# A graph-attention layer: each gather of a group of four starts on a step of its own of TensorE, in place of one start condition for the group

## The edit

Before, only the first gather of a group waits, for `z_ready` (the add) of four groups back. After, the constant `AHEAD` is gone and each of the four gathers of group g waits for a step of its own of PE: the first for half of the products of group g-2 (a new semaphore, raised behind the second of the four tiles), the second for all products of group g-2, the third for the edges of group g turned, the fourth for the one-hots of group g turned. The first two groups of the first window do not wait. `wait_apart` is a wait followed by the increment of a semaphore that nobody waits for.

```diff
@@ semaphores
+        z_half = sem("z_half")
         z_ps = sem("z_ps")
@@ def gathers(w, b):
                 for g, (a, n) in enumerate(GROUPS):
-                    if not isinstance(w, int) or at(w, g) > AHEAD:
-                        wait_apart(pool, z_ready, at(w, g) - AHEAD, past_pool)
+                    started = not isinstance(w, int) or w > 0
                     for t in range(a, a + n):
+                        if started or g >= 2:
+                            if t == a:
+                                wait_apart(pool, z_half, at(w, g) - 2, past_pool)
+                            elif t == a + 1:
+                                wait_apart(pool, z_ps, at(w, g) - 2, past_pool)
+                            elif t == a + 2:
+                                wait_apart(pool, edgeT_ps, at(w, g), past_pool)
+                            else:
+                                wait_apart(pool, onehotT_ps, at(w, g), past_pool)
                         nc.gpsimd.indirect_dma_start(
@@ def products(w, b, k, g):
                     mm = nc.tensor.matmul(ps_z[q][:, j, :], onehotT[:, q, j, :], xr_buf[:, b, :],
                                           start=False, stop=True)
+                    if j == n // 2 - 1:
+                        mm.then_inc(z_half, 1)
                 mm.then_inc(z_ps, 1)
```

More of the change, by code:

```diff
@@ L40 @@
 PREP = 6
-AHEAD = 4
 SEG_A, SEG_B, SEG_C = 3, 3, 5
```

## What the kernel has to compute

```python
sent   = einsum(nodes[senders], Ws_k) + Ws_b            # a gather of rows, one for each edge
e_att  = sent + einsum(edges, We_k) + We_b
recv   = einsum(nodes[receivers], Wr_k) + Wr_b
logits = einsum('ehd,do->eho', mish(e_att + recv), attn_w) + attn_b
w      = exp(logits - segment_max(logits, receivers)[receivers])
w      = w / segment_sum(w, receivers)[receivers]
out_nodes = segment_sum((w * e_att).reshape(E, 128), receivers)
return layernorm(x + out_nodes)
```

## The kernel as it stood

| | before |
|---|---|
| time, median of 3 runs | 2189.95 us (2189.39 to 2190.38) |
| time of the profiled execution | 2187.55 us |
| its span | 2185.6 us |
| mean granted TensorE clock | 0.944 |
| PE busy | 1637.8 us (75%) |
| DVE busy | 2026.5 us (93%) |
| ACT busy | 1633.8 us (75%) |
| POOL busy | 1568.1 us (72%) |
| DVE in the chain that ended last | 67% |
| adds by DVE of gathered rows, first and last start | 74.3 and 2149.5 us |

### Profiler output for the unedited kernel

The page is one execution under the profiler, slowest core; times in us unless marked ns, Lnnn a source line. Parts: engine busy times, 40 slices in busy tenths (PEclk is TensorE's granted clock), DMA queues, the critical chain, the costliest instruction groups (busy, mean ns, idle before and its releaser), DMA issues.

```text
span 2185.6 us, 45477 instructions
## 1 busy us (share of the span) xinstructions
PE 1637.8 (75%) x13618; PEld 1534.2 (70%) x13618; DVE 2026.5 (93%) x4348; ACT 1633.8 (75%) x2717; POOL 1568.1 (72%) x1640
## 2 busy tenths in 40 slices
PE   5677787787777777787777787777777777777775
PEld 5566776776767767676767676767676767667775
DVE  3789999999999999999999999999999999999997
ACT  1677877877777877877877877777877877877873
POOL 0677777777777777777777777777777777777771
PEclk9899999999998999999999999999999999999998
DMA  6533343343343343343343343343343343343330
GB/s 184 193 93 97 98 138 96 98 137 96 96 138 95 97 138 95 97 138 95 97 138 95 98 136 96 95 138 96 98 135 96 96 138 96 98 136 94 99 96 16
DMA packets 107468, 240.30 MB, mean 110 GB/s; under 512 B 46429, under 2 KB 73300, under 8 KB 100412
## 3 DMA queue, kind: packets, MB, share of 16 engines
q0 software_dynamic: 52224, 107.06, 18.4%
q1 hardware_dynamic: 53074, 132.41, 17.2%
q10 hardware_dynamic: 2142, 0.49, 0.1%
HBM read 230.09 MB, written 9.74 MB: 110 GB/s over the span
## 4 chain that ended last, share of the span: by engine, by line
DVE 67%; issue 15%; PE 13%; DVEq 2%; ACTq 1%; DMA 1%; POOL 1%; ACT 0%; SPq 0%; POOLq 0%
DVE onehot L1083 10%; DVE tbuf L1118 10%; DVE Z L1094 10%; DVE tbuf L1109 9%; DVE Z L1185 8%; DVE tbuf L1102 6%; PE ps_sum L803 4%; DVE logit L1124 4%; PE ps_z L791 3%; PE ps_z L792 2%; DVE item_run L1148 2%; PE ps_onehotT L777 1%; PE ps_z L739 1%; DVE run_max L1135 1%; DVE item_pen L1145 1%
## 5 line engine op out<-in xcount | busy, mean ns | idle before, releaser
L703 POOL DMA_INDIRECT gath<-xs_table,src_i x1632 | 1567.2, 960 | 569.4 <-issue 472.5
L791 PE MATMUL ps_z<-we_sb,edgeT 128*128 128x128 f32 x3264 | 681.5, 293 | 9.1 <-DMA xr_buf<-xr_table 9.1
L792 PE MATMUL ps_z<-xr_buf,onehotT 128*128 128x128 f32 x3264 | 672.3, 290 | 0.0
L791 PEld LDWEIGHTS ps_z<-we_sb,edgeT 128*128 128x128 f32 x3264 | 534.2, 206 | 11.4 <-issue 9.2
L777 PE MATMUL ps_onehotT<-ident_half,onehot 128*128 128x128 bf16 x1632 | 166.6, 227 | 495.4 <-DVE onehot L1083 494.7
L792 PEld LDWEIGHTS ps_z<-xr_buf,onehotT 128*128 128x128 f32 x3264 | 535.9, 206 | 0.0
L777 PEld LDWEIGHTS ps_onehotT<-ident_half,onehot 128*128 128x128 bf16 x1632 | 98.8, 100 | 581.0 <-DVE onehot L1083 580.4
L803 PE MATMUL ps_sum<-Z,onehot 128*128 128x132 f32 x3264 | 471.2, 293 | 7.7 <-DVE att L1204 4.5
L803 PEld LDWEIGHTS ps_sum<-Z,onehot 128*128 128x128 f32 x3264 | 418.4, 200 | 8.3 <-DVE att L1204 4.6
L902 ACT ACTIVATE tbuf<-tbuf 128x512 f32<-128x512 f32 x408 | 257.3, 631 | 185.0 <-DVE tbuf L1102 181.1
L895 ACT CAST onehotT<-ps_onehotT 128x512 f32<-128x512 bf16 x408 | 238.4, 584 | 132.0 <-PE ps_onehotT L777 126.0
(11 more groups left out here) (107 smaller groups left out, 1100.5 us busy)
## 6 DMA issues: line engine op xcount, KB each, us to landing
edge_buf<-in_edge_attr_dram SPq DMA_DIRECT2D x51, 2048.0 KB
gath<-xs_table,src_i POOLq DMA_INDIRECT x1632, 2.5
xr_buf<-xr_table SPq DMA_DIRECT2D x51, 64.0 KB
xr_in<-xr_table SPq DMA_DIRECT2D x51, 64.0 KB
x_in<-in_x_dram SPq DMA_DIRECT2D x51, 64.0 KB
out_dram<-y_out SPq DMA_DIRECT2D x51, 64.0 KB
xs_table<-onehot SPq DMA_DIRECT2D x2, 896.0 KB
xr_table<-Z SPq DMA_DIRECT2D x1, 1568.0 KB
```

Of the source, the lines that this page charges most:

```text
L703: nc.gpsimd.indirect_dma_start(gath[:, b, t, :], None, xs_dram, bass.IndirectOffsetOnAxis(ap=src_i[:, b, t:t + 1], axis=0))\
L791: nc.tensor.matmul(ps_z[q][:, j, :], edgeT[:, q, j, :], we_sb[:, :], start=True, stop=False)
L792: mm = nc.tensor.matmul(ps_z[q][:, j, :], onehotT[:, q, j, :], xr_buf[:, b, :], start=False, stop=True)
```

## Measured

The edit cost 4.4% of the run time.

The kernel after takes 2286.06 us (2279.67 to 2290.52) beside 2189.41 us for the kernel before in the same comparison, a ratio of 1.044 (95% interval 1.043 to 1.045). The forecast was 2182 us.

What follows compares the result with a forecast made beforehand. The prediction took DVE to bound the main stage (busy 2026.5 of 2185.6 us), with POOL close behind at about 2040 us. Saving 8 us at the clamp gave 2190 - 8 = 2182 us, range 2168 to 2203 us.

Steps and rivals of the forecast that it cites:

- that the lead covers the landing: At the add of gathered rows: 9 us from turned one-hots to add covers gathers landing 2.5 us after issue; DVE seldom waits.
- POOL's arrears: On POOL's gathers: POOL falls behind by one or two us in the short groups, which the 9 us cover.
- The other side that was named: Strongest way to a slower kernel, by clamp phase or late POOL: about 2210 us; slower by over 0.2%, chance 0.25.
- POOL coming too late in the short groups: On POOL's gathers: held in long groups, POOL comes too late in short ones, giving about 2210 us.
- a bad phase to the clamp: At DVE's clamp: a fixed phase puts a gather's slow part on it in half the groups, 49 us instead of 17.
- More waits on POOL are free in themselves: On POOL's gathers: additional waits cost little, as the gap is 0.30 us with or without one.
- The reading of the clamp: At DVE's clamp: 0.42 us starting 0.11 us into a gather, 0.66 us at 0.53 us; excess 17 us in all.
- 8 us were forecast: At DVE's clamp: about half of the 17 us excess goes, 8 us off the time.
- the reason given: For the clamp's gain: gathers tied to steps of PE keep a steadier phase to the clamp, saving 8 us.

## Afterwards

### Why the prediction was wrong

**The main cause.** The time rose from 2189 to 2286 us because the change shortens the lead of the gathers: the last gather of a window's third group starts about 5 us ahead of the time at which its add could begin, where it was 12.7 us. In nearly every window these gathers then meet the 2 MB load of edges. The load keeps the DMA engines 86% busy for 9 us, the gathers issued in it land at its end, and DVE stands still at that add. In all DVE waited 81.8 us for gathered rows, 4.4 us before. With the load cut to an eighth and everything else of the change kept, the kernel took 2192.2 us, and with the full load merely issued about 10 us later 2195.5 us. The same cut without the change gave 2183.0 us.

**The step that failed: that the lead covers the landing.** The prediction set 9 us, from the turning of a group's one-hots to its add, against 0.94 us of POOL, 2.5 us to landing and one or two us of arrears of POOL, and found DVE's wait for rows negligible; it was 81.8 us. The 9 us were read rightly: it is 9.1 us on the mean at the third group of the kernel before. Two terms set against them were too small. The one that cost the time is the 2.5 us to landing. It is a median, and the profile has the figure for a part of the gathers only; over the 47 waits at the third group the add was released 6.7 us after the start of the last gather. The other is POOL's arrears: the last gather of that group starts 3.9 us behind the turned one-hots, not one or two. It starts 6.7 us ahead of its add, and 1.4 us of that is the wait itself, so the lead was some 5 us where the prediction counted on 7 or more. The arrears by themselves do little: with the load cut to an eighth they were 4.3 us and the lead 4.8 us, and DVE waited only 8.5 us in all. Whether a lead of 7 us would have covered the late landings was not tested; with 10 us it did (2187.7 us).

The kernel before gave no hint of this in its waits, as its gathers ran 13 us ahead. The hint stood in its DMA queues: one load of 2048 KB for each window, and from 1012 to 1018 us, with the load under way, 0.14 MB moved on the gathers' queue of the 0.39 MB issued.

**The other side that was named.** The prediction held a time of about 2210 us possible, by POOL coming too late in the short groups or by a bad phase to the clamp. Rows did come late, but POOL's pace was only a part of it: it helps to bring the third group's gathers into the load, and by itself it costs at most about 9 us (2192.2 us with the change and the cut load, 2183.0 us with the cut load alone). With the same four waits one group earlier the kernel took 2187.7 us. The bad phase to the clamp did not come about.

**What held.** More waits on POOL are free in themselves: the kernel with all four, one group earlier, took 1.000 of the time of the kernel before (0.999 to 1.001). The reading of the clamp holds too: in the kernel before, the 100 of the 408 clamps that start 0.5 to 0.7 us into a gather take 0.58 us on the mean, the others 0.43. There are 52 such clamps in the kernel after, and the clamp's mean went from 463 to 445 ns, 7.2 us in all, where 8 us were forecast. That the number fits is in part luck, for the reason given is not shown. POOL stood idle over 0.1 us longer than its usual 0.30 us ahead of only 127 of the 1568 gathers from the third window on, so most gathers were not tied to a step of PE. And with the change left out and the load cut to an eighth, the clamp took 449 ns as well:

```profile
L1104 DVE TENSOR_SCALAR tbuf<-Z 128x512 f32<-128x512 f32 x408 | 183.3, 449 | 2.1
```

Nor did such a gain show in the time where nothing else was lost: in the kernel with the waits one group earlier DVE was busy 2020.0 us, 6.5 us less than before, but waited 64.4 us for PE at the window's maxima in place of 57.2 us.

**The rest of the loss.** Some 19 us are a longer wait of DVE for PE at the window's maxima (57.2 to 76.4 us). In the kernel after, PE stood idle 3.79 us for one-hots behind DVE's stop at 1021 us, and the granted clock was then 0.51 from 1027 to 1034 us, the lower of TensorE's levels (1.2 GHz). Such a stretch is in the kernel before as well (0.52 from 1024 to 1031 us), but over the execution the mean granted clock fell from 0.944 to 0.906. With the load cut it was 0.939 again and this wait 64.4 us (65.5 us with the load cut and the change left out), so some 12 of the 19 us go with the late rows. That PE's longer idling is what lowered the clock, and that the lower clock is what lengthened this wait, was not tested by itself.

**How the load holds the gathers up** is open in part. Between 1012 and 1018 us the gathers' queue moved 0.13 MB of the 0.33 MB issued, in 52 packets, beside 1.65 MB of the load's queue. The Trainium skill (DMA: Bandwidth & Descriptors, section "Queues, rings and completion order") says that each DMA engine takes turns between the queues with work, one whole packet at a time. By that rule large packets of the load would squeeze out the gathers' small ones; the run with the load in eight pieces, 16 KB for each partition made into 2 KB, agrees in direction (2240.3 us, 0.20 MB of gathers in 6 us), but gave back only half. The counts do not come out at one for one either: a gather makes 32 packets in the profile (52224 for 1632), so five want 160, yet only 52 passed while 93 packets of 8 KB or more did (433 less the 340 under 8 KB). So turns by packet alone are not shown to be the cause.

### What to carry to other kernels

When a change shortens the lead of small transfers, check it against the time that a transfer takes while the largest load of the loop is under way, not against the median to landing: here 6.7 us against 2.5. Count the lead from where the issuing engine will really be, with its arrears after the change: here 4 us behind the step that it waits for. The trace of the kernel before can show the delay already, in what the small transfers' queue moves during a load. List the bulk loads with their size and place in the loop, and see which small transfers will now be issued inside them; keeping the lead (no loss), moving the load (about 90 of 97 us back) or splitting it (46 us back) are three ways out.

### What was not expected of the hardware

The profile's "us to landing" for the gathers has a median of 2.5 us before and after (2.4 to 2.7 before, 2.4 to 3.4 after), although DVE waited at them 6.7 us after the start of the last one. It covers only a part of the gathers: for the five of 1012 to 1018 us, inside the load, there is no figure, and none for the four of 1006 to 1011 us, ahead of it:

```profile
gath<-xs_table,src_i POOLq DMA_INDIRECT x5
```

```profile
gath<-xs_table,src_i POOLq DMA_INDIRECT x4
```

A landing figure of this kind is thus no proof that no gather was late; the wait of the engine that uses the rows is. Also, a load of 2 MB issued in eight DMAs occupied the queue of SyncE for 4.07 us in place of 0.33.
